# Four expert slots under way after attention, in quarter pieces, and a hold for the recurrence in the static order

**Trace summary.** How to read it: one execution, slowest core, us unless ns; L and a number is a source line. 1 busy time by engine, 2 the same in 40 slices (tenths; PEclk the granted TensorE clock), 3 DMA queues, 4 the chain that set the end, 5 groups by cost and what they waited for, 6 DMA issues and landing times. The chain is left out here.

```text
span 1411.7 us, 32877 instructions
## 1 busy us (share of the span) xinstructions
PE 1155.5 (82%) x9961; PEld 862.9 (61%) x9961; DVE 809.4 (57%) x1739; ACT 650.8 (46%) x2050; POOL 778.7 (55%) x1258
## 2 busy tenths in 40 slices
PE   3887786788788998878999878998798987988791
PEld 2544455465556656556667556777777776777671
DVE  4777889888986577657788867433211511231111
ACT  2333331455464465535664445336455554554340
POOL 2444556745758645875446786575732763314604
PEclk9988999999997699888998889659899887999996
DMA  4700001122222111211121222122443444435632
GB/s 126 218 1 0 1 1 32 49 70 59 83 63 72 39 47 52 64 46 44 44 55 53 82 65 72 40 73 87 112 124 97 120 121 119 112 109 145 177 109 65
DMA packets 117638, 107.58 MB, mean 76 GB/s; under 512 B 15540, under 2 KB 88541, under 8 KB 117469
## 3 DMA queue, kind: packets, MB, share of 16 engines
q1 hardware_dynamic: 106704, 88.01, 22.3%
q0 software_dynamic: 8192, 16.79, 4.0%
q10 hardware_dynamic: 2573, 0.69, 0.2%
HBM read 76.73 MB, written 28.70 MB: 75 GB/s over the span
## 5 line engine op out<-in xcount | busy, mean ns | idle before, releaser
L752 POOL TENSOR_TENSOR acc<-acc,term 128x512 f32<-128x512 f32 x219 | 288.5, 1317 | 78.5 <-DVE term L1279 60.2
L1095 PE MATMUL bank<-w,hT 128*128 x1472 | 261.2, 313 | 29.1 <-ACT hT L922 16.5
L922 ACT ACTIVATE hT<-bank,b1T 128x128 f32<-128x128 f32 x736 | 218.7, 372 | 93.5 <-PE bank L1082 87.7
L1095 PEld LDWEIGHTS bank<-w,hT 128*128 128x128 f32 x1472 | 215.6, 213 | 56.9 <-issue 48.7
L1279 DVE TENSOR_TENSOR term<-bank,V 128x512 f32<-128x512 f32 x251 | 168.0, 683 | 71.0 <-PE bank L1047 49.9
L1082 PE MATMUL bank<-xTb,w1b 128*128 128x128 f32 x1040 | 188.2, 315 | 9.4 <-ACT xTb L910 9.1
L778 POOL DMA_INDIRECT back<-sorted_y,slot_i x128 | 126.5, 988 | 124.4 <-DMA sorted_y<-ysb 80.9
L1386 DVE TENSOR_TENSOR ysb<-bank,b2bc 128x128 f32<-128x128 f32 x184 | 52.6, 286 | 247.2 <-PE bank L1095 217.6
L942 ACT ACTIVATE hid<-bank 128x16 f32<-128x16 f32 x512 | 93.7, 183 | 217.8 <-PE bank L1122 214.9
L1122 PEld LDWEIGHTS bank<-hid,abcT 128*32 128x32 f32 x4096 | 86.9, 114 | 159.0 <-ACT hid L942 92.8
L1250 DVE SCALAR_TENSOR_TENSOR made<-bank,qkvb,K 128x512 f32<-128x512 f32 x251 | 176.4, 741 | 12.0 <-PE bank L1010 8.2
(11 more groups left out here) (168 smaller groups left out, 1907.0 us busy)
## 6 DMA issues: line engine op xcount, KB each, us to landing
w1b<-in_W SPq DMA_DIRECT2D x130, 256.0 KB, 2.7
K<-in_W SPq DMA_DIRECT2D x54, 256.0 KB, 2.7
xsb<-sorted_x SPq DMA_DIRECT2D x184, 64.0 KB
sorted_y<-ysb SPq DMA_DIRECT2D x184, 64.0 KB
X<-in_x SPq DMA_DIRECT2D x64, 64.0 KB
out_x<-X SPq DMA_DIRECT2D x64, 64.0 KB
sorted_x<-K SPq DMA_DIRECT2D x14, 256.0 KB, 3.6
back<-sorted_y,slot_i POOLq DMA_INDIRECT x128
```

Of the source, the lines that this page charges most:

```text
L752: nc.gpsimd.tensor_tensor(acc[:], acc[:] if k > 1 else term[0][:], term[k % NTERM][:], ALU.add).then_inc(S["terms_added"], 1)
L922: last = nc.scalar.activation(tile(hT[u], c), tile(bank[4 + u], c), ACT.Gelu, bias=b1T[:, ds(bias[n] + c, 1)])
L1095: last = nc.tensor.matmul(bank[4 + n % 2][:, 0:D], tile(hT[n % 2], c), w2[:, ds(second[n] + c * D, D)], start=(c == 0), stop=(c == HC - 1) ...
```

**Timings so far.**

| | before |
|---|---|
| time, median of 3 | 1408.0 us |
| profiled execution, own time / span | 1413.61 / 1411.7 us |
| PE busy | 1155.5 us (82%) |
| DVE busy | 809.4 us (57%) |
| POOL busy | 778.7 us (55%) |
| ACT busy | 650.8 us (46%) |
| granted TensorE clock, mean | 0.88 |
| attention's last term (L1279) begins in | 920 to 940 us |
| last recurrence state begins at | 1246.6 us |

**Computes.**

```python
x = x + attention(layernorm(x))     # 16 x 512 tokens of 128; 11 scales, shifts back in time
x = x + ffn(layernorm(x))           # 8 experts, one per token
x = x + rnn(layernorm(x))
x = x + ffn(layernorm(x))           # the same experts again

def rnn(x):                         # einsum with B before, residual and layernorm behind
    h = tanh(h @ A.T + xb_t)        # 512 steps, one after the other
    y = h @ C.T

def ffn(x):
    e = argmax(x @ Wg.T)
    y = gelu(x @ W1[e] + b1[e], exact) @ W2[e] + b2[e]    # 128 -> 512 -> 128
```

**Modification.** From the first slot of the fifth job on, a slot takes one of four places in turn instead of one of two. The two new ones use PSUM banks 2 and 3 and SBUF buffers that attention's products had, so those slots wait for attention's last term. Their hidden, gelu and result work is cut in quarters. And in the scheduler a recurrence step of chunk 10 or later is picked as if it could begin 0.2 us sooner than it can.

```diff
+HOLD_US, HOLD_FROM = 0.2, 10
+SLOT_BANK = [4, 5, 2, 3]
+WIDE_JOB = 4
+WIDE = SLOTS_BEFORE[WIDE_JOB]
+def place(s):
+    if s < WIDE:
+        return s % 2
+    return [2, 3, WIDE % 2, 1 - WIDE % 2][(s - WIDE) % 4]
+def parts(s):
+    return HC if s >= WIDE else 2          # HC is 4
+def prior(s):
+    return next((m for m in range(s - 1, max(s - 5, -1), -1) if place(m) == place(s)), -1)
 # timeline()
-        piece("PE", "turn", s, 0, 0.31, rank, [("loadx", s, 0), past("yadd", s - 2), prev])
-        piece("ACT", "turned", s, 0, 0.29, rank, [("turn", s, 0), past("hidden", s - 2, 1)])
-        for h in range(2):
-            piece("PE", "hidden", s, h, 0.66, rank, [("turned", s, 0), ("loadw", s, 0), ("hidden", s, 0) if h else None])
-            piece("ACT", "gelu", s, h, 0.74, rank, [("hidden", s, 1), past("result", s - 2, 1), ("gelu", s, 0) if h else None])
-            piece("PE", "result", s, h, 0.68, rank, [("gelu", s, 1), ("result", s, 0) if h else None])
-        piece("DVE", "yadd", s, 0, 0.3, rank, [("result", s, 1), past("store", s - 2)])
+        piece("PE", "turn", s, 0, 0.31, rank,
+              [("loadx", s, 0), past("yadd", prior(s)), prev] + ([LAST_READS[1]] if s == SLOTS_BEFORE[WIDE_JOB] else []))
+        piece("ACT", "turned", s, 0, 0.29, rank, [("turn", s, 0), past("hidden", prior(s), parts(prior(s)) - 1)])
+        last = parts(s) - 1
+        for h in range(last + 1):
+            piece("PE", "hidden", s, h, 1.32 / (last + 1), rank,
+                  [("turned", s, 0), ("loadw", s, 0), ("hidden", s, h - 1) if h else None])
+            piece("ACT", "gelu", s, h, 1.48 / (last + 1), rank,
+                  [("hidden", s, last), past("result", prior(s), parts(prior(s)) - 1), ("gelu", s, h - 1) if h else None])
+            piece("PE", "result", s, h, 1.36 / (last + 1), rank, [("gelu", s, last), ("result", s, h - 1) if h else None])
+        piece("DVE", "yadd", s, 0, 0.3, rank, [("result", s, last), past("store", prior(s))])
...
-                choice = (at, todo[key][2], ready, key)
+                held = HOLD_US if todo[key][2] == URGENT and key[1] >= HOLD_FROM else 0.0
+                choice = (at - held, todo[key][2], ready, key, at)
...
-            if pick is not None and (best is None or pick[0] < best[1][0]):
+            if pick is not None and (best is None or pick[4] < best[1][4]):
 # build()
+        hT += prod[0:2]
+        xTb += [prod[2][:, u * P:(u + 1) * P] for u in range(2)]
+        ysb += [prod[3][:, u * P:(u + 1) * P] for u in range(2)]
...
                 elif what == "turn":
                     pe.wait_ge(xs_in[n % X_RING], 16 * (n // X_RING + 1))
-                    if n >= 2:
-                        pe.wait_ge(S["y_ready"], nth("yadd", n - 2))
-                    nc.tensor.transpose(bank[4 + n % 2][:, 0:P], xsb[n % X_RING][:], ident).then_inc(S["x_turned"], 1)
+                    if n >= WIDE:
+                        pe.wait_ge(S["terms_ready"], nth("term", CHUNKS - 1, last_term(CHUNKS - 1)))
+                    if prior(n) >= 0:
+                        pe.wait_ge(S["y_ready"], nth("yadd", prior(n)))
+                    nc.tensor.transpose(bank[SLOT_BANK[place(n)]][:, 0:P], xsb[n % X_RING][:], ident).then_inc(S["x_turned"], 1)
```

More of the change, by code:

```diff
@@ L63, with uses @@
 LATE = CHUNKS_BEFORE[LATE_JOB]
+SLOT_BANK = [4, 5, 2, 3]
[9 more added lines that the diff above has]
+    return next((m for m in range(s - 1, max(s - 5, -1), -1) if place(m) == place(s)), -1)
+def uses(s):
+    return sum(1 for m in range(s + 1) if place(m) == place(s))
 POW = [1 << m for m in range(9)]
@@ L300, in timeline @@
               [("texp", n, 0), past("loadw", s - 1)]
-              + ([LAST_READS[0]] if 0 <= late < LATE_RING else [past("hidden", s - ring, 1)]), lands=3.2)
+              + ([LAST_READS[0]] if 0 <= late < LATE_RING else [past("hidden", s - ring, parts(s - ring) - 1)]), lands=3.2)
         piece("SP", "loadx", s, 0, 0.15, rank, [("scatter", n, x.tiles - 1), past("turn", s - X_RING), past("loadx", s - 1)],
               lands=2.6)
-        piece("PE", "turn", s, 0, 0.31, rank, [("loadx", s, 0), past("yadd", s - 2), prev])
-        piece("ACT", "turned", s, 0, 0.29, rank, [("turn", s, 0), past("hidden", s - 2, 1)])
-        for h in range(2):
-            piece("PE", "hidden", s, h, 0.66, rank, [("turned", s, 0), ("loadw", s, 0), ("hidden", s, 0) if h else None])
-            piece("ACT", "gelu", s, h, 0.74, rank, [("hidden", s, 1), past("result", s - 2, 1), ("gelu", s, 0) if h else None])
-            piece("PE", "result", s, h, 0.68, rank, [("gelu", s, 1), ("result", s, 0) if h else None])
-        piece("DVE", "yadd", s, 0, 0.3, rank, [("result", s, 1), past("store", s - 2)])
+        piece("PE", "turn", s, 0, 0.31, rank,
[9 more added lines that the diff above has]
+        piece("DVE", "yadd", s, 0, 0.3, rank, [("result", s, last), past("store", prior(s))])
         piece("SP", "store", s, 0, 0.15, rank, [("yadd", s, 0), past("store", s - 1),
@@ L360, in timeline @@
                     at = max(at, bank_free)
-                choice = (at, todo[key][2], ready, key)
+                held = HOLD_US if todo[key][2] == URGENT and key[1] >= HOLD_FROM else 0.0
+                choice = (at - held, todo[key][2], ready, key, at)
                 if pick is None or choice[0] < pick[0] - 1e-9 or (abs(choice[0] - pick[0]) < 1e-9 and choice[1:3] < pick[1:3]):
                     pick = choice
-            if pick is not None and (best is None or pick[0] < best[1][0]):
+            if pick is not None and (best is None or pick[4] < best[1][4]):
                 best = (e, pick)
         assert best is not None, [k for k in todo if k not in begin][:10]
-        e, (at, _, _, key) = best
+        e, (_, _, _, key, at) = best
         _, us, _, _, lands, bank0 = todo[key]
@@ L407, in fillings @@
         if what == "turn":
-            reader.pop(4 + n % 2)
-        elif what == "result" and k == 1:
-            reader[4 + n % 2] = "yadd", n, 0
+            reader.pop(SLOT_BANK[place(n)])
+        elif what == "result" and k == parts(n) - 1:
+            reader[SLOT_BANK[place(n)]] = "yadd", n, 0
         elif what == "rT":
@@ L600, in build @@
         w1_late_in = [sem(f"w1_late_in{u}") for u in range(LATE_RING)]
-        ys_out = [sem(f"ys_out{u}") for u in range(2)]
+        ys_out = [sem(f"ys_out{u}") for u in range(4)]
         scattered = [sem(f"scattered{u}") for u in range(2)]
@@ L636, in normalised, with of_part @@
             return xnj[p % XN_RING] if p < LATE else V[:, (p - LATE) * CW:(p - LATE + 1) * CW]
+        def of_part(n, k):
+            return range(k * HC // parts(n), (k + 1) * HC // parts(n))
         def held(eng, value, top):
@@ L643, in tiles_scattered, with stores_of_place @@
             return 16 * sum(JOB[m].tiles for m in range(n % 2, n + 1, 2))
-        def stores_of_parity(n, u):
-            return 16 * sum(1 for s in range(SLOTS_BEFORE[n + 1]) if s % 2 == u)
+        def stores_of_place(n, u):
+            return 16 * sum(1 for s in range(SLOTS_BEFORE[n + 1]) if place(s) == u)
         block = ctx.enter_context(nc.Block())
@@ L679, in _ @@
                     elif n >= W_RING and not 0 < late < LATE_RING:
-                        sp.wait_ge(S["hidden_ready"], nth("hidden", n - ring, 1))
+                        sp.wait_ge(S["hidden_ready"], nth("hidden", n - ring, parts(n - ring) - 1))
                     e = sp.value_load(te_i[:, n:n + 1], min_val=0, max_val=NE - 1)
@@ L696, in _ @@
                         sp.wait_ge(S["y_added"], nth("gadd", CHUNKS_BEFORE[j - 1] - 1))
-                    sp.dma_start(ys[j % 2][s * P:(s + 1) * P, :], ysb[n % 2][:]).then_inc(ys_out[n % 2], 16)
+                    sp.dma_start(ys[j % 2][s * P:(s + 1) * P, :], ysb[place(n)][:]).then_inc(ys_out[place(n)], 16)
                 elif what == "outst":
@@ L772, in _ @@
                     if k == 0:
-                        for u in range(2):
-                            pool.wait_ge(ys_out[u], stores_of_parity(n, u))
+                        for u in range(4):
+                            if stores_of_place(n, u):
+                                pool.wait_ge(ys_out[u], stores_of_place(n, u))
                     if k % TPC == 0 and p >= 2:
@@ L907, in _ @@
                     act.wait_ge(S["x_turned"], nth("turn", n))
-                    if n >= 2:
-                        act.wait_ge(S["hidden_ready"], nth("hidden", n - 2, 1))
-                    nc.scalar.activation(xTb[n % 2][:], bank[4 + n % 2][:, 0:P], ACT.Copy).then_inc(S["x_turned_copy"], 1)
+                    if prior(n) >= 0:
+                        act.wait_ge(S["hidden_ready"], nth("hidden", prior(n), parts(prior(n)) - 1))
+                    nc.scalar.activation(xTb[place(n)][:], bank[SLOT_BANK[place(n)]][:, 0:P], ACT.Copy).then_inc(S["x_turned_copy"], 1)
                 elif what == "gelu":
-                    j, u = JOB_OF_SLOT[n], n % 2
+                    j, u = JOB_OF_SLOT[n], place(n)
```

(21 more changed lines are left out.)

**Forecast.** The prediction took TensorE as close to the bound, busy 320 and idle 51 of the last 371 us. It took 13 us off after the recurrence and 12 beside it: 1408 - 13 - 12 = 1383 us, range 1350 to 1409.

**After the run.** The edit cost 1.8% of the run time.

The changed kernel takes 1427.76 us (median of 10 runs, 1422.93 to 1435.12) beside 1402.89 us for the kernel before on the same chip (median of 10): 1.018 times, 95% interval 1.0145 to 1.0215. It is slower by about 25 us. The forecast was 1383 us. A profiled execution lies up to 0.8% off the median of its kernel, so kernels are compared by the ratios of their runs, and not by the profiled times.

What follows compares the result with a forecast made beforehand.

Steps and rivals of the forecast that it cites:

- The change can only win idle time, the work itself stays: From about 1012 us on, TensorE is busy 320 of 371 us; only its 51 us of idle time can be won.
- a lower clock in one sentence, under a *busier* TensorE: A granted clock below the present 0.90 to 0.97 would also make the kernel slower; no size of its own.
- The hold makes the recurrence end sooner, perhaps by 20 us or more, and the slots it overtakes move behind it: From chunk 10 on, ready steps go ahead of slot pieces; only the idle time saved beside the recurrence counts.
- The 12 us taken for idle time won beside it: Beside the recurrence, 12 of TensorE's 26 us of idle time were to be saved.
- Quarter pieces halve what a step may find in front of it: Beside the recurrence, smaller slot pieces halve the work ahead of a step; part of the 12 us term.
- Four slots under way gain 13 us after the recurrence: After 1247 us, 42 slots at 2.9 us each instead of 3.24 take 123 us instead of 136, 13 us less.
- The last gather and add stay: The kernel's end, 1383 to 1411 us, was to stay as it is.
- The way to the other side: The hold idles TensorE up to 0.2 us before 192 steps, 38 us, against 13 won: 1433 us; slower by over 1%: 0.12.

**Why the prediction was wrong.**

**The main cause.** The kernel became 1.8% slower because hold and quarter pieces together put little more than one quarter of a slot between two steps of the recurrence, and with that order TensorE sat at its lower clock for most of the last six chunks. In 1001 to 1106 us three chunks of the recurrence passed with 12 slots beside them, at a granted clock of 0.50; the kernel before did 22 in that time, at 0.92. With halves in place of quarters, and everything else of the change kept, 22 slots passed beside 95 states in 110 us, at 0.91, and the kernel took 1373.3 us, 0.9775 of before. With the hold taken out and the quarters kept it took 1393.0 us, 0.9923 of before. The hold alone, on two places in halves, gave 1.0051. Neither part loses alone as the pair does.

**Where the time went.** From the first state of chunk 10, where the hold begins, to the last slot, with about the same work, TensorE was busy 359 us instead of 320, and idle 47 us instead of 51. Of these, 2 us instead of 19 are matmuls without use. The mean clock of this stretch was 0.74 instead of 0.92. Chunk 10 began 11 us sooner, which pays back a part: the profiled span is 1433.9 us instead of 1411.7. So the loss is work that took longer, not waiting. Keeping TensorE going in the gaps ahead of the chunks, in an otherwise equal order, gave 1.0044 instead of 1.018, and one useless matmul ahead of each step gave 1.0014, with a mean clock of the profiled execution of 0.88 and 0.87 instead of 0.84. Both added work to TensorE and still gained, so the low clock was worth at least 1.4 to 1.7%, most of the loss.

**The stops of the recurrence.** The slots that were starved are those that the recurrence itself needs: slots are handled in jobs, each for a few chunks, and chunk 13 begins only when the fifth job's slots are done, gathered and added. So after chunk 12 the recurrence stood still for 53 us, and for 32 us more ahead of chunk 15, and it ended at 1280 us, 33 us later than before. Both kernels with added matmuls had the first stop too, of 51 and 55 us. But TensorE was idle for only 10 of the 53 us, as it had other slots to do, and the kernel with the hold alone had a stop of 39 us and lost 0.5% in all. What the stops cost by themselves no run isolates.

**The change can only win idle time, the work itself stays.** This is the step that failed. The prediction gave no term to TensorE's work taking longer, and that term is the loss: 39 us more busy time. A slot matmul averages 478 to 492 ns in 1001 to 1106 us and 302 ns in the same stretch of before. The prediction named a lower clock in one sentence, under a *busier* TensorE, and gave it no term. The kernel before had shown what it looks like: TensorE busy 54.9 of 55 us at 0.50, from 895 to 950 us. And the 320 us called work include 19 us of matmuls without use, so TensorE was less close to its bound than was said.

**The hold makes the recurrence end sooner, perhaps by 20 us or more, and the slots it overtakes move behind it.** This failed too, and it is how the first step came to fail. The pace of the steps did rise, to 1.09 us from 1.22 even at the lower clock. But the slots are not all work that can wait: two passes share the jobs, and those of the first pass feed the recurrence, which ended 33 us later. The 12 us taken for idle time won beside it nearly came, 16 us idle instead of 26, and were no gain, as the busy time there rose from 209 to 263 us. "Quarter pieces halve what a step may find in front of it" counted the gain of a small piece and not that an order with one piece to a step then moves half as much.

**Four slots under way gain 13 us after the recurrence.** Right in kind and a little small: 2.82 us for a slot, against a forecast of 2.9. The prediction counted one of the slots of before twice; 41 in 136 us are 3.32 us each, so the gain is about 20 us, an estimate from these numbers. Four places alone, with halves and no hold, gave 0.9838, about 23 us over the whole kernel. This gain was there in the changed kernel too and the pair of hold and quarters ate it.

**The last gather and add stay.** Right, 27 us after, 28 before.

**The way to the other side.** The prediction's strongest way to a loss gave 1433 us, close to the 1428 measured, but for another reason: up to 0.2 us of idle TensorE before each of 192 steps. There was none in the 105 us; TensorE is shown busy in all of them. So that closeness is luck. With two slots in halves the hold alone cost 0.5%, 7 us by the medians and not 38.

**The clock.** The granted clock fell behind an idle gap of 3.5 us that began at 992 us, but also at 1060 us in the run with that gap filled, where TensorE was busy 3.86 of the 4 us ahead. And it stayed at 0.50 for over 100 us in which TensorE is shown busy. The Trainium skill, "TensorE: Matmul & The Clock Gate", Part 1, says that the throttled state is the default and that activity releases it. The trace agrees where slots run alone: the clock is back at 1.00 in 1115 to 1120 us, once the steps have stopped. In the 105 us before, steps of eight 16-column matmuls with mostly one quarter piece between them did not bring it back, though the profile shows TensorE busy. Halves between the steps went with 0.91. With the hold taken out and quarters kept, nearly four slot matmuls went with a step, as with halves, and the clock was 0.77. Which property of the mixture counts, the runs do not show.

**What to carry to other kernels.**

When a serial chain shares an engine with bulk work, ask what the chain itself will need from the bulk work later: giving it every slot now can stop it later. Cut pieces and priority go together, so judge them in one table; a piece half as large, taken once for each step, is half the throughput. And work is not a fixed number of microseconds: a change in what stands between the small matmuls of a chain needs a term for the clock, read from stretches of the profile that show the lower one. Ask too how much of a busy share is matmuls without use.

**What the hardware did that was not expected.**

- TensorE stayed at its lower clock for 105 us while the profile shows it busy without a gap (1001 to 1106 us, 0.50). The kernel before had 55 us of this too (895 to 950 us, busy 54.93, 0.50).
- Useless matmuls made a kernel faster: 186 of 128x256, one ahead of each step, moved the changed kernel from 1.018 to 1.0014 of before; 144 in the gaps ahead of the chunks, to 1.0044.
- The clock can fall with no long idle gap ahead: from 1.00 to 0.60 at 1060 us in the run with the gaps filled, after 40 us of steps and pieces at 1.00 with TensorE busy 38 of them. With one useless matmul ahead of each step it was 1.00 for 50 us and 0.51 for the next 38.
